# First two up products by weight halves, last rounding on VectorE, base weights loaded late, another order around the last score and in the adapter

**Profile.** The page is one execution under the profiler, slowest core; times in us unless marked ns, Lnnn a source line. Parts: engine busy times, 40 slices in busy tenths (PEclk is TensorE's granted clock), DMA queues, the critical chain, the costliest instruction groups (busy, mean ns, idle before and its releaser), DMA issues.

```text
span 141.4 us, 3008 instructions; the slowest of 8 cores (137.7 to 141.4 us)
## 1 busy us (share of the span) xinstructions
PE 131.2 (93%) x1146; PEld 95.8 (68%) x1146; DVE 84.1 (59%) x182; ACT 82.1 (58%) x170; POOL 51.7 (37%) x75
## 2 busy tenths in 40 slices
PE   6948999999998989999999988999999999989982
PEld 2415776766855676557656645887979899979661
DVE  0055577869979235756239585781655439997730
ACT  4118666699348996986698467643334343244361
POOL 4005398400020000849547720134145458650600
PEclk9997799999999999999999999999999999999999
DMA  4899999995799999999999999996003691000012
GB/s 103 179 295 329 229 373 355 306 309 198 213 285 311 285 366 350 297 385 318 318 387 331 378 292 339 302 267 173 14 15 59 188 370 45 0 0 0 17 64 74
DMA packets 9263, 32.23 MB, mean 228 GB/s; under 512 B 1360, under 2 KB 4192, under 8 KB 6432
## 3 DMA queue, kind: packets, MB, share of 16 engines
q1 hardware_dynamic: 8928, 31.49, 70.7%
q10 hardware_dynamic: 320, 0.54, 1.6%
HBM read 29.39 MB, written 2.64 MB: 227 GB/s over the span
## 4 chain that ended last, share of the span: by engine, by line
PE 61%; ACT 11%; DVE 11%; DMA 6%; issue 4%; POOL 3%; ACTq 0%; DVEq 0%
PE bank_h L1167 7%; DMA ring<-w_up 6%; PE bank_pair L76 4%; PE bank_pair L78 3%; PE bank_pair L77 3%; PE bank_pair L1234 3%; PE bank_g L1282 3%; PE bank_o L76 3%; PE bank_p L1244 2%; PE bank_o L77 2%; ACT quant L554 2%; PE bank_o L78 2%; PE bank_u L76 2%; PE bank_p L78 2%; PE bank_p L76 2%
## 5 line engine op out<-in xcount | busy, mean ns | idle before, releaser
L493 POOL TENSOR_TENSOR act_lo<-act_f,act_hi 128x256 fp32r<-128x256 f32 x15 | 11.8, 791 | 24.0 <-ACT act_hi L719 24.0
L1167 PE MATMUL bank_h<-ring,small 128*32 128x512 f32 x128 | 16.9, 601 | 0.0
L485 POOL TENSOR_TENSOR wc_lo<-wc_raw,wc_hi 128x1024 fp32r<-128x1024 f32 x6 | 14.1, 2361 | 6.5 <-ACT wc_hi L572 4.4
L719 ACT ACTIVATE act_hi<-act_f 128x256 fp32r<-128x256 f32 x16 | 6.7, 418 | 11.5 <-DVE act_f L997 11.5
L407 POOL TENSOR_SCALAR mean_sq<-sumsq 128x2 f32<-128x2 f32 x6 | 1.2, 195 | 32.6 <-ACT xn L521 32.1
L929 DVE TENSOR_REDUCE s_max<-bank_pair 128x8 f32<-128x512 f32 x8 | 5.5, 690 | 9.3 <-PE bank_pair L1234 9.3
L76 PE MATMUL bank_pair<-h_hi,wc_hi 128*128 128x256 f32 x32 | 9.3, 292 | 0.8 <-issue 0.8
L76 PE MATMUL bank_p<-h_hi,wc_hi 128*128 128x256 f32 x32 | 9.1, 284 | 0.1
L77 PE MATMUL bank_pair<-h_lo,wc_hi 128*128 128x256 f32 x32 | 8.9, 278 | 0.0
L77 PE MATMUL bank_p<-h_lo,wc_hi 128*128 128x256 f32 x32 | 8.9, 277 | 0.0
L78 PE MATMUL bank_pair<-h_hi,wc_lo 128*128 128x256 f32 x32 | 8.9, 277 | 0.0
(11 more groups left out here) (229 smaller groups left out, 391.2 us busy)
## 6 DMA issues: line engine op xcount, KB each, us to landing
ring<-w_hyper SPq DMA_DIRECT2D x16, 1024.0 KB, 13.4
wc_raw<-w_ffn SPq DMA_DIRECT2D x3, 1024.0 KB, 12.5
ring<-w_up SPq DMA_DIRECT2D x3, 512.0 KB, 11.0
ring<-w_down SPq DMA_DIRECT2D x1, 1024.0 KB, 16.3
wb<-w_attn SPq DMA_DIRECT2D x1, 1024.0 KB, 18.9
adapter_weights<-hy_out SPq DMA_DIRECT2D x16, 64.0 KB, 9.4
adapter_weights<-hy_more SPq DMA_DIRECT2D x16, 64.0 KB, 6.0
nat<-natural_rows SPq DMA_DIRECT2D x2, 512.0 KB, 10.7
```

What stands on the lines that cost most here:

```text
L485: pool.tensor_tensor(wc_lo[:, i, cols], wc_raw[:, i, cols], wc_hi[:, i, cols].bitcast(F32), ALU.subtract).then_inc(ffn_lo_made, 1)
L493: pool.tensor_tensor(act_lo[:, m], act_f[:, m % 2], act_hi[:, m].bitcast(F32), ALU.subtract).then_inc(act_lo_made, 1)
L719: act.activation(act_hi[:, m], act_f[:, m % 2], ACT.Identity).then_inc(act_hi_made, 1)
L1167: ins = pe.matmul(bank_h[32 * j:32 * (j + 1), :], cond2[:, :], slot_of(HYPER_PIECE[k])[:, j * 512:(j + 1) * 512], start=True, stop=True)
```

**Timings so far.**

| | before |
|---|---|
| timed executions, median (lowest to highest) | 142.0 us (141.71 to 144.4) |
| the profiled execution's own time | 143.15 us |
| its span, slowest core (the others) | 141.4 us (137.7 to 139.3) |
| TensorE busy | 131.2 us, 93% |
| VectorE, ScalarE, GpSimd busy | 84.1, 82.1, 51.7 us |
| moved | 32.23 MB, mean 228 GB/s |

**Computes.**

```python
def L0(x, cond):                       # quantised gated layer
    h = x * ((cond @ norm_w.T + 1)[:, None, :] * rsqrt(mean(x * x) + 1e-6))
    val, gate = split(h @ up_w.T, 2)   # 256 -> 2 x 1024
    h = val * gelu(gate)
    return act_quant(h) @ weight_quant(down_w).T + x     # 1024 -> 256, rounded to 8 bits / ternary

def L1(x, t):                          # attention, 16 heads of 16, then a gated layer 256 -> 1024 -> 256
    x = x + a_alpha(t) * attention(ada_rmsnorm(x, t), W_q, W_k, W_v, W_o)
    return x + f_alpha(t) * (silu(n @ gate_w.T) * (n @ hidden_w.T) @ out_w.T + out_b)   # n = ada_rmsnorm(x, t)

def L2(x, c):                          # layer norm plus tanh(c @ lin_w.T + lin_b), times weight, plus bias
    ...

def L3(x, h):                          # adapter whose weights are made for each sequence
    Wd_b = Wd + 0.1 * (h @ Wdd.T + bdd).reshape(B, 128, 256)
    Wu_b = Wu + 0.1 * (h @ Wdu.T + bdu).reshape(B, 256, 128)
    return x + relu(x @ Wd_b.T + bd) @ Wu_b.T + bu
```

**Change tried.** First up product: TensorE takes the first feature half for tiles 0 and 1, then the second half for both. GpSimd makes the low part of the first half weight (VectorE did); ScalarE splits the input of tile 1 before the second half weight. Last rounding: the subtraction of the rounding constant for tile 3 moves from ScalarE to VectorE. Base weights: the load of 512 KB leaves the early queue and is issued after the last score, into the place of `km1`; `base` is computed in the gated layer of L1, no longer at the first score. Orders: the last score goes ahead of the turning back of block 0, the adapter piece of b = 6 goes behind the last score, the small turn of conditions goes from b = 4 to b = 2, ahead of `keys(1)`; one product of the last `c_down` series moves behind three others; in the adapter tile 2 is turned before `d_straight(1)`, and VectorE conditions tile 2 before it normalises tile 3.

```diff
@@ memory
-             ("base_in", [P, 4, D], F32), ("after_base", [P, 1016], F32),     # in ffn_pad
+            [("base_in", [P, 4, D], F32)])                                   # in up_pad, over km1
@@ sync
                 load_hyper(2)
-                sp.dma_start(base_in[:, :, :], w_base).then_inc(base_ld, 16)
                 load_hyper(3)
 ...
                     store_chunks(i)
+                sp.wait_ge(score_done, NB)
+                sp.dma_start(base_in[:, :, :], w_base).then_inc(base_ld, 16)
                 sp.wait_ge(nat_st, 16)
@@ gpsimd
+                pool.wait_ge(up_hi_made, 1)
+                pool.tensor_tensor(wa_lo[:, 0, 0], up_in(0, 0), wa_hi[:, 0, 0].bitcast(F32), ALU.subtract).then_inc(up_lo_first, 1)
                 split_a(1)
@@ scalar
                 up_high(0, 0)
                 a_high(0)
+                a_high(1)
                 up_high(0, 1)
-                a_high(1)
 ...
                 hyper_out(3)
-                quants(3)
                 queries_out(0)
 ...
+                    if b == 7:
+                        hyper_out(HYPER_AT_B[6])
                     exponent(b)
 ...
-                    hyper_out(HYPER_AT_B[b])
-                    if b == 4:
+                    if b != 6:
+                        hyper_out(HYPER_AT_B[b])
+                    if b == 2:
                         act.wait_ge(nat_turned, 1)
 ...
                 results_out(0)
-                results_out(1)
                 bias_up(2)
                 relu(2)
+                results_out(1)
                 bias_up(3)
@@ vector
                 a_scale(0)
-                split_up(0, 0)
+                a_scale(1)
                 dve.wait_ge(a_hi_made, 1)
                 dve.tensor_tensor(a_lo[:, 0], a_h[0], a_hi[:, 0].bitcast(F32), ALU.subtract).then_inc(a_lo_dve, 1)
-                a_scale(1)
                 split_up(0, 1)
 ...
                 quantise(3)
+                dve.wait_ge(round_done, TILES)
+                dve.wait_ge(q_turned, 2)
+                dve.tensor_scalar(quant[:, 1], prod[3], MAGIC, None, ALU.subtract).then_inc(quant_last, 1)
 ...                                                   # at b == 0 of the scores:
-                        dve.wait_ge(base_ld, 16)
-                        for i in range(2):
-                            step(dve.scalar_tensor_tensor(out=base[:, i], ...
 ...                                                   # in block 0 of the gated layer:
+                    if m == 7:
+                        dve.wait_ge(base_ld, 16)
+                        for part in range(2):
+                            dve.scalar_tensor_tensor(out=base[:, part], ...).then_inc(base_made, 1)
 ...
+                d_condition(2)
+                layer_norm(3)
+                d_condition(3)
                 whole_weights(1, 1, 1)
-                layer_norm(3)
-                d_condition(2)
-                d_condition(3)
@@ tensor
-                def first_up():
+                def first_ups():
                     hi, lo = ([w[:, 0, c] for c in range(DC)] for w in (wa_hi, wa_lo))
                     pe.wait_ge(up_hi_made, 1)
+                    for t in range(2):
+                        pe.wait_ge(a_hi_made, t + 1)
+                        pe.matmul(a_u[t][:, :], a_hi[:, t, 0], hi[0], start=True, stop=False)
+                        pe.wait_ge(up_lo_first, 1)
+                        pe.matmul(a_u[t][:, :], a_hi[:, t, 0], lo[0], start=False, stop=False)
+                        pe.wait_ge((a_lo_dve, a_lo_pool)[t], 1)
+                        pe.matmul(a_u[t][:, :], a_lo[:, t, 0], hi[0], start=False, stop=False)
                     pe.wait_ge(up_hi_made, 2)
+                    for t in range(2):
+                        pe.matmul(a_u[t][:, :], a_hi[:, t, 1], hi[1], start=False, stop=False)
+                        pe.matmul(a_u[t][:, :], a_lo[:, t, 1], hi[1], start=False, stop=False)
+                        pe.wait_ge(up_lo_dve, 1)
+                        pe.matmul(a_u[t][:, :], a_hi[:, t, 1], lo[1], start=False, stop=True).then_inc(a_up_done, 1)
 ...
                 for b in range(NB):
+                    score(b)
                     if b == 7:
                         b_turn_back(0)
-                    score(b)
 ...
                         turn_probs(b - 1)
+                    if b == 7:
+                        hyper(HYPER_AT_B[6])
 ...
-                    hyper(HYPER_AT_B[b])
+                    if b != 6:
+                        hyper(HYPER_AT_B[b])
                     if b == 2:
+                        natural_turn()
                         keys(1)
-                    if b == 4:
-                        natural_turn()
 ...
-                for M in (last - 2, last - 1):
-                    c_down(M, 0)
+                c_down(last - 2, 0)
                 for M in (last - 6, last - 5, last - 4):
                     c_down(M, 1)
+                c_down(last - 1, 0)
                 c_down(last, 0)
 ...
                 d_up(0)
+                d_turn(2)
                 d_straight(1)
-                d_up(1)
-                d_turn(2)
                 d_turn(3)
                 d_down(2)
+                d_up(1)
                 d_down(3)
```

More of the change, by code:

```diff
@@ L55 @@
 C_NORM, C_AG, C_AB, C_AA, C_FG, C_FB, C_FA, C_LIN = range(8)
-CT_STEPS, BASE_STEPS = 5, 7
+CT_STEPS = 5
 SLOTS = 4
@@ L148, in build @@
             "ring_pad", [("ring", [P, SLOTS, PIECE], F32)], [("wd", [P, NB, D], F32), ("wu", [P, NB, D], F32)])
-        (wa_hi, wa_lo), (km1, q1, o0, o1, hy_more, nat) = shared(
+        (wa_hi, wa_lo), (km1, q1, o0, o1, hy_more, nat), (base_in,) = shared(
             "up_pad",
@@ L152, in build @@
             [("km1", [P, 2, DC * BS, L], F32), ("q1", [P, DC * BS, 2, L], F32)]
-            + [(n, [P, DC, BT], F32) for n in ("o0", "o1")] + [("hy_more", [P, 2, 2, 512], F32), ("nat", [P, TILES, 2, D], F32)])
+            + [(n, [P, DC, BT], F32) for n in ("o0", "o1")] + [("hy_more", [P, 2, 2, 512], F32), ("nat", [P, TILES, 2, D], F32)],
+            [("base_in", [P, 4, D], F32)])
         (ones, ident_bf, absmax, q_step, q_inv, y_scale, part_max, abs_sum, w_scale, w_rec,
-          gelu, quant, q_t, wd_q, base_in, _, condw_in, _, prod_01, a_hi, a_lo), (_, wc_raw), (wc_hi, wc_lo) = shared(
+          gelu, quant, q_t, wd_q, _, condw_in, _, prod_01, a_hi, a_lo), (_, wc_raw), (wc_hi, wc_lo) = shared(
             "ffn_pad",
@@ L160, in build @@
              ("gelu", [P, 3, QW], F32), ("quant", [P, 2, FF], BF16), ("q_t", [P, 2, FC, P], BF16), ("wd_q", [P, FC, D], BF16),
-             ("base_in", [P, 4, D], F32), ("after_base", [P, 1016], F32),
+             ("after_weights", [P, 4 * D + 1016], F32),
              ("condw_in", [C, 7 * D], F32), ("after_condw", [P, D], F32), ("prod_01", [P, 2, FF], F32),
@@ L227, in build @@
             sem(n) for n in ("ct0_done", "ct_rows_done", "ct_rows_made", "ct_done", "tanh_made", "step_done"))
-        up_hi_made, up_lo_dve, up_lo_pool = sem("up_hi_made"), sem("up_lo_dve"), sem("up_lo_pool")
+        up_hi_made, up_lo_first, up_lo_dve, up_lo_pool = sem("up_hi_made"), sem("up_lo_first"), sem("up_lo_dve"), sem("up_lo_pool")
         abs_made, abs_summed, w_rec_made, wdq_made = (
@@ L238, in build @@
             sem("a_" + n) for n in ("up_done", "gelu_done", "prod_done", "part_done", "absmax_done", "small_done", "round_done", "quant_done"))
-        y_scale_made = sem("a_y_scale_made")
+        y_scale_made, quant_last = sem("a_y_scale_made"), sem("a_quant_last")
         q_turned, qt_made, a_down_done, a_resid_done = sem("q_turned"), sem("qt_made"), sem("a_down_done"), sem("a_resid_done")
@@ L260, in build @@
             sem("nat_" + n) for n in ("cols_made", "turned", "rows_made", "st", "ld"))
+        base_made = sem("base_made")
         c_bias_made, c_scaled, c_resid_done = sem("c_bias_made"), sem("c_scaled"), sem("c_resid_done")
@@ L316, in load_hyper @@
                     elif before == UP_01:
-                        sp.wait_ge(up_lo_dve, 2 * DC)
+                        sp.wait_ge(up_lo_first, 1)
+                        sp.wait_ge(up_lo_dve, 2 * DC - 1)
                     elif before == UP_23:
@@ L568, in ffn_high @@
                         act.wait_ge(a_resid_done, TILES)
-                        act.wait_ge(step_done, BASE_STEPS)
                     act.wait_ge(ffn_ld[i], 16)
@@ L973, in _ @@
                         a_residual(3)
-                        dve.wait_ge(base_ld, 16)
-                        for i in range(2):
-                            step(dve.scalar_tensor_tensor(out=base[:, i], in0=base_in[:, 2 * i + 1], scalar=0.1,
-                                                          in1=base_in[:, 2 * i], op0=ALU.mult, op1=ALU.add))
-                        assert steps[0] == BASE_STEPS
                     if b == 1:
@@ L1014, in whole_weights @@
                     dve.wait_ge(ld[g], 16)
+                    dve.wait_ge(base_made, part + 1)
```

(28 more changed lines are left out.)

**Outcome.** The edit saved 1.2% of the run time.

| | before | after |
|---|---|---|
| timed executions, median (lowest) | 142.34 us (141.71) | 140.82 us (139.86) |
| ratio, 95% interval | | 0.9883 (0.9844 to 0.9921) |
| profiled execution's own time, span of its slowest core | 143.15, 141.4 us | 140.52, 138.7 us |
| TensorE busy on that core | 131.2 us, 93% | 128.8 us, 93% |
| VectorE, ScalarE, GpSimd busy | 84.1, 82.1, 51.7 us | 85.5, 81.0, 52.9 us |

The kernel became 1.2% faster: by the ratio 142.34 x 0.0117 = 1.7 us, with the interval 1.1 to 2.2 us.

What follows compares the result with a forecast made beforehand. TensorE, busy for 131.2 of 141.4 us, was taken to bound the kernel. Small waits of 1.5 us and the start's 1.0 gave 2.5 us, less 0.2 for later waits: predicted 139.7 us, range 138.3 to 141.5.

Steps and rivals of the forecast that it cites:

- The small waits: TensorE's waits at the first score, keys(1), the turn of block 0 and the last down series: 0.3 to 0.4 us each, sum 1.5.
- 1.0 us at the start: First up product, core with the late second weight half: 1.0 us back of the 3.3 us it ended behind core 0.
- What leaves ScalarE or VectorE alone is free: Whole kernel: TensorE bounds it, so only closing TensorE's gaps counts; work taken off ScalarE or VectorE alone gains nothing.
- 0.4 us at the first score: First score in the attention: TensorE's wait for ScalarE behind the last rounding closes, 0.4 us.
- 0.3 us ahead of keys(1): At keys(1): 0.3 us, with the small turn put ahead of it and 0.88 us of base work gone from VectorE.
- 0.4 us at the low part in the last down series: Last down series: TensorE's wait for the low part closes, 0.4 us.
- 0.4 us before the turn of block 0 behind the last score: Behind the last score: TensorE's gap before the turn of block 0 closes, 0.4 us.
- The adapter counted as nothing: Adapter: tile 2 starts some 0.8 us earlier, but tile 3's later normalising and its turn eat that; counted nothing.
- About 0.5 us at the start of an ordinary core: First up product on a core without the late load: the new start is worth about 0.5 us.
- The slower side: New gap of 1 to 2 us before the second weight quarter on every core lowers the clock: 145.0 us; slower 0.03.
- the 0.2 us that it had taken off beforehand: Taken off the sum of all terms for gains that meet a later wait: 0.2 us.

**Why the prediction was right, and where it was not.**

The forecast was 139.7 us from 142.0, 2.3 us less. Measured were 140.82 us from 142.34, a ratio of 0.9883 (0.9844 to 0.9921), some 1.7 us less: the right side and inside the range, smaller than forecast. The small waits were priced well. The largest term of the sum, 1.0 us at the start, stood on an uncommon core, and the range was wide enough to take that miss.

The main cause of the outcome is a sum of short TensorE gaps closed on every core. Between its first conditioning product and its end TensorE was busy almost without pause. Times between fixed products of TensorE were compared, as the median over the cores with a mean granted clock above 0.98 (called undisturbed here). Behind the start four places gave 0.39, 0.39, 0.35 and 0.15 us, while one cost 0.11 us, 1.17 us in all. They were put back one by one, the last two in one kernel, and each time the stretch concerned grew again; the late base weights alone weren't put back. With the last rounding on ScalarE again the stretch from the `condw_in` products to the first score grew from 27.18 to 27.59 us; with the small turn at its old place the one from there to the score of b = 6 grew from 24.27 to 24.59 us; with the old order at the end the gated layer grew from 41.70 to 42.16 us and the adapter from 8.17 to 8.32 us. The rest is the start. With the new start alone the median core took 138.15 us against 138.6, and with only the start put back 137.6 against 137.4: 0.2 to 0.45 us. The median undisturbed core went from 138.6 to 137.4 us in all, 1.2 us; that the slowest core's time fell by 1.7 us lies within the interval of that figure, 1.1 to 2.2 us.

Step by step, as the prediction put it:

- "What leaves ScalarE or VectorE alone is free": held. ScalarE lost a rounding, and the gain was exactly TensorE's wait of 0.4 us behind it, not the 1.16 us of the instruction.
- 0.4 us at the first score: measured 0.39.
- 0.3 us ahead of keys(1): measured 0.32 by the turn alone, of 0.39 us in that stretch; the other 0.07 us stay open. The reason that the base work was part of it failed: with that work gone from VectorE and the turn back, the wait of 0.3 us was there again.
- 0.4 us at the low part in the last down series: measured 0.35.
- 0.4 us before the turn of block 0 behind the last score: failed. That wait vanished, but the next adapter piece waited 0.49 us instead, since the piece moved behind the last score is evicted by ScalarE after two other instructions and there is only one bank for pieces. The stretch from the score of b = 6 to the gated layer grew by 0.11 us; with the old order around the last score it was 12.14 us again on the two cores without a stop.
- The adapter counted as nothing: it gave 0.15 us. The forecast that the turn of tile 3 eats the lead was right in kind (TensorE waits 0.6 us there for the normalised tile), not in full.
- 1.0 us at the start of the slowest core: failed in what it stood on. The prediction took one core of one execution for the rule. That core was 3.3 us behind core 0, at 141.4 us, in an execution of 143.15 us, above the median. Over all executions with core lists, 4 of 96 undisturbed cores of the kernel before had such a mean clock (0.987 or 0.988), and 10 of 176 of the kernels with the new start, at 138.9 to 141.5 us. The new start helps a late second half weight, but the clock also falls behind a late later quarter (a wait of 1.32 us, then a granted clock of 0.56 for 3 us) or a stop of TensorE in the attention (1.89 us, then 0.69 for 4 us).
- About 0.5 us at the start of an ordinary core: measured 0.2 to 0.45. The forecast didn't count that GpSimd takes 1.27 us for the low part of the first half weight, where VectorE took 0.69: TensorE waits 0.2 to 0.5 us for it on 13 of 34 undisturbed cores with the new start.
- The slower side, a new gap of 1 to 2 us ahead of the second weight quarter on every core that pulls the clock down: it didn't come on every core, and the first stretch shortened by 0.21 us in the median. One of the 34 cores had the gap, 1.77 us long, and its granted clock stayed at 1.00.

What the sum of the prediction held too much is thus 0.5 us at the last score (0.4 expected, 0.1 lost) and 0.5 to 0.8 us at the start, less 0.15 us in the adapter and the 0.2 us that it had taken off beforehand.

Part of the lead was lost again on some cores, too. TensorE's waits for the adapter's weights of 0.4 us and more were in no core's list before; after, three of eight cores have them, 0.4, 0.4 and 1.0 us in all, so core 3 lost 1.0 us there. The time from the score of b = 6 to the gated layer was 0.1 to 3.6 us longer than usual on 14 of 38 undisturbed cores of the changed kernel and of those with one part of it put back, by stops of TensorE in the larger cases, and 0.3 us longer on 2 of 12 with all of the attention's orders as before; over all cores of each kind that is 0.28 us against 0.05 in the mean. The DMA engines were busy for nine tenths or more all through the attention, but no run isolated the cause of either loss.

**What to carry to other kernels.**

Where one engine is busy for 93% of the span, price a reordering by that engine's own waits, and for each wait closed ask which buffer the moved work holds and who frees it: here 0.4 us became 0.5 us of another wait. Measure changes of 0.1 to 0.4 us by stretches between two marks on each core rather than by the time of the slowest core, which varied by 1.3 us in undisturbed executions of the changed kernel (139.86 to 141.12 us). Before taking the slowest core's gap for the typical one, look at the other seven and at whether the profiled execution lies above the median.

**What the runs showed of the hardware.**

The stretches repeat astonishingly well. From the `condw_in` products to the first score the six undisturbed cores with the old rounding took 27.58 to 27.60 us, and those of the changed kernel 27.18 to 27.19.

Some stops of TensorE have no releaser in the profile. They appeared in the same place, after 14 of 16 equal products in the attention of b = 4 ahead of `b_out(0)`, in several kernels: 0.77 us on core 5 of the changed kernel, 0.49 us on a core with the old last score, 1.59 us on one with the old rounding, 1.89 us on one with the old start. In the last case the instruction queue moved one packet of 0.02 MB in the 5 us around the stop, beside DMA engines that were 98.5% busy with the kernel's own queue. That this is a late load of instructions was not tested. The Trainium skill, page "Runtime: NRT & Kernel Launch", section "Instruction fetch mechanics", says that a sequencer fetches its instructions in blocks over a DMA queue of its own while it runs on, at a cost that is "mostly hidden". If the stops are such fetches, which no run here shows, these are cases where the cost isn't hidden.

TensorE's granted clock fell from the higher level (2.4 GHz) toward the lower (1.2 GHz) behind waits of 2.1, 1.89 and 1.32 us, and products of 128x512 then took 0.43 us instead of 0.23 from start to start. Not every wait of that length did it: behind one of 1.77 us (core 5 of the kernel with the old order at the end) and a stop of 1.59 us (core 3 of the one with the old rounding) the granted clock stayed at 1.00. In these traces the length of the wait alone doesn't tell whether the clock falls. The Trainium skill, page "TensorE: Matmul & The Clock Gate", section "Wait — 56ns, not 53.3ns?", gives 426.7 and 215.7 ns from start to start for them at the two levels. These traces agree to 0.02 us.
